# Last batch on a path of its own, and products of ones on TensorE behind 29 steps of the last batches

**Trace summary.** How to read it: one execution, slowest core, us unless ns; L and a number is a source line. 1 busy time by engine, 2 the same in 40 slices (tenths; PEclk the granted TensorE clock), 3 DMA queues, 4 the chain that set the end, 5 groups by cost and what they waited for, 6 DMA issues and landing times.

```text
span 409.7 us, 8312 instructions
## 1 busy us (share of the span) xinstructions
PE 335.8 (82%) x2744; PEld 253.4 (62%) x2744; DVE 237.0 (58%) x567; ACT 201.8 (49%) x543; POOL 194.5 (47%) x244
## 2 busy tenths in 40 slices
PE   6727598898999897999897888455477999999993
PEld 2414475675866665867676566343342999899882
DVE  3355826468889687798687783936147523223220
ACT  2411666867786686677787367141110523323320
POOL 5312634378495684684964628381013224324322
PEclk9566969989999899899999899855558999999997
DMA  8953382653847548457376203993601211111111
GB/s 245 319 123 89 91 192 67 157 111 86 191 139 175 123 133 198 92 155 199 64 202 159 104 25 109 376 380 107 206 22 29 76 40 32 58 47 38 53 48 40
DMA packets 36695, 52.25 MB, mean 128 GB/s; under 512 B 10495, under 2 KB 28744, under 8 KB 36390
## 3 DMA queue, kind: packets, MB, share of 16 engines
q1 hardware_dynamic: 28716, 34.78, 32.8%
q10 hardware_dynamic: 6288, 12.33, 9.1%
q0 software_dynamic: 1648, 4.59, 3.7%
HBM read 42.81 MB, written 9.31 MB: 127 GB/s over the span
## 4 chain that ended last, share of the span: by engine, by line
PE 50%; DVE 14%; DMA 12%; SPq 8%; POOL 6%; issue 6%; ACT 2%; POOLq 0%; DVEq 0%; ACTq 0%
PE ps L591 48%; DVE ps L1758 4%; DMA W<-d_q 4%; SPq L508 4%; DMA d_k<-W 3%; DMA d_q<-hold 2%; DMA W<-d_delta 2%; SPq L518 2%; PE ps L595 2%; SPq L489 1%; DVE W L1871 1%; POOL W L1518 1%; DVE hold L1655 1%; POOL W L1508 1%; DMA hold<-d_x,hold 1%
## 5 line engine op out<-in xcount | busy, mean ns | idle before, releaser
L591 PE MATMUL ps<-W 125*32 125x112 f32 (+2 forms) x1280 | 94.2, 273 | 29.6 <-DMA W<-d_q 12.1
L591 PEld LDWEIGHTS ps<-W 125*32 125x32 f32 (+2 forms) x1280 | 63.7, 128 | 55.6 <-issue 20.6
L1758 DVE TENSOR_REDUCE ps<-ps 112x2 f32<-112x750 f32 x64 | 60.5, 946 | 37.3 <-PE ps L591 36.2
L1225 ACT ACTIVATE W<-ps 125x448 f32<-125x448 f32 x96 | 50.3, 548 | 22.5 <-PE ps L591 21.7
L591 PE MATMUL ps<-hold,proj 128*128 128x128 f32 (+2 forms) x288 | 53.9, 336 | 2.5 <-ACT W L1153 2.0
L1399 ACT ACTIVATE hold<-ps,consts 128x128 f32<-128x128 f32 x88 | 25.0, 369 | 49.5 <-PE ps L591 49.5
L591 PEld LDWEIGHTS ps<-hold,proj 128*128 128x128 f32 x288 | 39.9, 199 | 10.5 <-issue 2.9
L1635 POOL DMA_INDIRECT out_x<-hold x11 | 16.3, 1480 | 56.3 <-DVE hold L2076 56.3
L1042 ACT ACTIVATE hold<-ps 128x224 f32<-128x224 f32 (+5 forms) x72 | 25.3, 354 | 32.9 <-PE ps L591 19.7
L1535 POOL TENSOR_TENSOR rstd<-ve,expo 112x1 f32<-112x1 f32 x24 | 15.0, 627 | 55.6 <-DVE ve L1658 55.6
L591 PE MATMUL ps<-W,hold 128*128 x176 | 40.9, 386 | 0.0
(11 more groups left out here) (168 smaller groups left out, 557.8 us busy)
## 6 DMA issues: line engine op xcount, KB each, us to landing
W<-in_L_ffn_W SPq DMA_DIRECT2D x10, 1024.0 KB, 12.4
W<-in_L_ffn_W ACTq DMA_DIRECT2D x6, 1024.0 KB, 5.2
d_k<-W SPq DMA_DIRECT2D x16, 281.2 KB, 3.6
W<-d_k SPq DMA_DIRECT2D x16, 281.2 KB
hold<-in_ctxT SPq DMA_DIRECT2D x8, 375.0 KB, 3.9
W<-d_k SPq DMA_DIRECT2D x16, 187.5 KB
W<-d_q SPq DMA_DIRECT2D x48, 56.0 KB, 3.1
d_x<-hold ACTq DMA_DIRECT2D x8, 224.0 KB, 2.9
```

The source lines that it names most:

```text
L591: return pe.matmul(o, lhsT=l, rhs=r, start=start, stop=stop, skip_group_check=True)
L1225: act.activation(pexp[g % 2][0:LT, t, :], pE[n % 2][0:LT, 0:HG * T], ACT.Exp).then_inc(exp_done, 1)
L1758: dve.tensor_reduce(mx[:, 2 * i:2 * i + 2], pS[0:T, :, 0:L], X, ALU.max).then_inc(mx_done, 1)
```

**Starting point.**

- time, median of 3: 411.93 us
- time of the profiled execution: 411.66 us
- its span: 409.7 us
- busy: TensorE, VectorE, ScalarE, GpSimd: 335.8, 237.0, 201.8, 194.5 us
- mean granted clock of TensorE: 0.883
- share of the chain that ended last: TensorE, VectorE, DMA, GpSimd: 50%, 14%, 12%, 6%

**Task.**

```python
x = x + attention(layernorm(x), ctx, ctx, tau, delta)          # 16 heads
h = bit_linear(layernorm(x), w1)                               # 1024 hidden
h = silu(depthwise_conv1d(h, conv_w, conv_b))                  # 3 taps along the rows
x = x + bit_linear(h, w2)                                      # act_quant: rounds to max |row| / 127
align = softmax(mask(layernorm(x) @ W_a @ ctx.T)) * gauss      # window of at most 36
x = x + tanh(concat([align @ ctx, layernorm(x)]) @ W_c.T)
xn = layernorm(x); logits = xn @ Wr + br                       # 8 experts
x = x + gate * (gelu(xn @ W1[e] + b1[e]) @ W2[e] + b2[e])      # e = argmax(logits), row by row
```

**Modification.** For the last batch (`END`), the three convolution steps `t_right`, `t_taps` and `t_conv` move from GpSimd to VectorE; the maximum over the hidden values and their quantisation are made in two halves, and the down product starts behind the first half; the two layer normalisations are made by VectorE from mean and reciprocal deviation, without the step that makes a bias on GpSimd and the activation on ScalarE; the half of the output product that doesn't need the attention weights is made ahead, into another bank (`pC`). `w_fill` puts 121 products of ones behind 29 steps of TensorE's queue, all after the last score maxima are taken.

```diff
-    LAST = 8
+    LAST = 7
+    END = B - 1
+        amc2 = prod2[:, 448:448 + T]
+        right2 = prod2[:, 0:M0 // 2 * T].rearrange("p (m t) -> p m t", t=T)
+        pC = ps[:, 0, :]
...
 # TensorE
+            def w_fill(b, ones):
+                if b in ones:
+                    pe.wait_ge(nm_ready, B)
+                    spin(ones[b])
 t_down(b):
                 for m in range(M0):
-                    last = mm(pZ[0:T, 0:D], hq[:, m, :], w2T[:, m, :], m == 0, m == M0 - 1)
+                    if b == END and m == M0 // 2:
+                        pe.wait_ge(hq_ready, b + 2)
+                    last = mm((pC if b == END else pZ)[0:T, 0:D], hq[:, m, :], w2T[:, m, :], m == 0, m == M0 - 1)
+            def u_wx(b):
+                if b == END:
+                    pe.wait_ge(nm_ready, B)
+                    pe.wait_ge(xn2T_sb, b + 1)
+                    for k in range(DC):
+                        mm(pC[0:T, 0:D], xn2T[:, k, :], WcT[:, DC + k, :], k == 0, False)
 u_wc(b):
+                if b == END:
+                    mm(pC[0:T, 0:D], alT[:, :], V2[b % 2][:, :], False, True).then_inc(wc_ps, 1)
+                    return
 u_xn3T(b):
-                if b <= 6:
+                if b <= 5:
                     pe.wait_ge(thx_ready, b + 2)
+                if b == 6:
+                    pe.wait_ge(alT_sb, 8)
...
                 t_h(i - 3, 0)
+                w_fill(i - 3, {7: 5})
                 a_scoresT(i - 2, 9)
+                w_fill(i - 2, {7: 2})
                 u_xn2T(i - 4)
+                w_fill(i - 4, {7: 1})
                 t_h(i - 3, 1)
+                w_fill(i - 3, {6: 3})
                 u_sc(i - 4)
+                w_fill(i - 4, {6: 9, 7: 6})
+                u_wx(i - 4)
                 a_scoresT(i - 2, 11)
+                w_fill(i - 2, {7: 5})
                 a_pv(i - 2, 2)
+                w_fill(i - 2, {7: 3})
                 a_pv(i - 2, 3)
+                w_fill(i - 2, {7: 1})
                 u_router(i - 6)
+                w_fill(i - 6, {4: 2, 6: 8, 7: 1})
                 u_alT(i - 4)
+                w_fill(i - 4, {6: 4, 7: 3})
                 u_xn3T(i - 5)
+                w_fill(i - 5, {4: 1, 5: 2, 6: 4, 7: 7})
                 t_amcT(i - 3)
+                w_fill(i - 3, {5: 1, 6: 3, 7: 9})
                 a_scoresT(i - 1, 0)
+                w_fill(i - 1, {7: 3})
                 a_scoresT(i - 1, 1)
+                w_fill(i - 1, {7: 1})
                 t_dg2(i - 3)
+                w_fill(i - 3, {6: 7, 7: 7})
                 a_scoresT(i - 1, 2)
+                w_fill(i - 1, {7: 2})
                 a_scoresT(i - 1, 3)
+                w_fill(i - 1, {7: 1})
                 t_down(i - 3)
+                w_fill(i - 3, {6: 5, 7: 15})
...
 # GpSimd, for which >= 2 of the last batch: no step for nmr
+                if b == END and which >= 2:
+                    pool.tensor_tensor(rstd[:, which, s], ve[:, which:which + 1], expo[0:T, :], ALU.pow).then_inc(ln_rs[which], 1)
+                    return
...
 # VectorE
+            def t_amax0(b):
+                if b == END:
+                    step(dve.tensor_reduce(amc2, th[:, 0:M0 // 2, :].rearrange("p m t -> p t m"), X, ALU.max, apply_absolute_value=True))
 t_amax(b):
+                if b == END:
+                    step(dve.tensor_reduce(amc[:, :], th[:, M0 // 2:M0, :].rearrange("p m t -> p t m"), X, ALU.max,
+                                           apply_absolute_value=True))
+                    tt(amc[:, :], amc[:, :], amc2, ALU.max).then_inc(amc_ready, 1)
+                    return
 t_hq(b, part):
+                if b == END:
+                    ms = slice(part * M0 // 2, (part + 1) * M0 // 2)
+                    step(tt(th[:, ms, :], th[:, ms, :], pZ[:, 128:128 + T].unsqueeze(1).to_broadcast([128, M0 // 2, T]), ALU.mult))
+                    ts(hq[:, ms, :], th[:, ms, :], MAGIC, MAGIC, ALU.add, ALU.subtract).then_inc(hq_ready, 1)
+            def u_ln(b):
+                if b == END:
+                    ts(xm[:, :], x2[:, :], mv[:, 2, 0:1], rstd[:, 2, b % 2:b % 2 + 1], ALU.subtract, ALU.mult).then_inc(xn2_ready, 1)
+            def u_ln3(b):
+                if b == END:
+                    ts(xall[:, b, 0:D], xall[:, b, D:2 * D], mv[:, 3, 0:1], rstd[:, 3, b % 2:b % 2 + 1], ALU.subtract, ALU.mult)\
+                        .then_inc(xn3_ready, 1)
 order of VectorE's queue in an iteration:
+                u_ln(i - 5)
                 a_max(i - 2, 1)
+                t_right(i - 4, 0)
                 t_h(i - 4, 1)
                 u_sc(i - 5)
+                t_taps(i - 4, 0)
+                t_conv(i - 4, 0)
                 u_al(i - 5)
                 u_lg(i - 7)
+                t_right(i - 4, 1)
+                t_taps(i - 4, 1)
+                t_conv(i - 4, 1)
                 t_silu(i - 4, 0)
+                t_amax0(i - 4)
                 t_silu(i - 4, 1)
                 t_amax(i - 4)
                 u_stats3(i - 5)
                 t_q2(i - 4)
+                u_ln3(i - 5)
                 t_x1(i - 3)
```

More of the change, by code:

```diff
@@ L176, in pixart_block @@
         prod = hb(128, DC, L)
+        prod2 = prod.rearrange("p k l -> p (k l)")
         ew = [hb(128, DC, WC) for i in range(2)]
@@ L606, in w_sum @@
             @batch
+            def w_fill(b, ones):
+                if b in ones:
+                    pe.wait_ge(nm_ready, B)
+                    spin(ones[b])
+            @batch
             def w_sum(b):
@@ L846, in u_xn2T @@
                 pe.wait_ge(xn2_ready, b + 1)
-                pe.wait_ge(x2_ready, b + 1)
+                if b <= 6:
+                    pe.wait_ge(x2_ready, b + 1)
+                if b == B - 1:
+                    pe.wait_ge(hq_ready, 8)
                 for k in range(DC):
@@ L1273, in u_ln @@
             def u_ln(b):
[L1275 to L1279, removed]
+                if b < END:
+                    act.wait_ge(ln_rs[2], b + 1)
+                    if b >= 1:
+                        act.wait_ge(xn2T_ps, b)
+                    act.activation(xm[:, :], x2[:, :], ACT.Identity, bias=nmr[:, 2, b % 2:b % 2 + 1],
+                                   scale=rstd[:, 2, b % 2:b % 2 + 1]).then_inc(xn2_ready, 1)
             @batch
@@ L1308, in u_thx @@
                     act.wait_ge(x3_ready, b)
-                act.activation(thx[:, :], pZ[0:T, 0:D], ACT.Tanh).then_inc(thx_ready, 1)
+                act.activation(thx[:, :], (pC if b == END else pZ)[0:T, 0:D], ACT.Tanh).then_inc(thx_ready, 1)
             @batch
             def u_ln3(b):
-                act.wait_ge(ln_rs[3], b + 1)
-                act.activation(xall[:, b, 0:D], xall[:, b, D:2 * D], ACT.Identity, bias=nmr[:, 3, b % 2:b % 2 + 1],
-                               scale=rstd[:, 3, b % 2:b % 2 + 1]).then_inc(xn3_ready, 1)
+                if b < END:
+                    act.wait_ge(ln_rs[3], b + 1)
+                    act.activation(xall[:, b, 0:D], xall[:, b, D:2 * D], ACT.Identity, bias=nmr[:, 3, b % 2:b % 2 + 1],
+                                   scale=rstd[:, 3, b % 2:b % 2 + 1]).then_inc(xn3_ready, 1)
             @batch
@@ L1798, in t_x1, with t_stats @@
                 tt(x1[b % 2][:, :], pX[0:T, 0:D], x0b[b % 2][:, :], ALU.add).then_inc(x1_done, 1)
+            @batch
+            def t_stats(b):
                 dve.wait_ge(x1_done, b + 1)
@@ L1842, in t_right @@
                     if half:
-                        dve.wait_ge(taps_added, 2 * b + 1)
+                        dve.wait_ge(cu_made, b + 1)
                     ms = slice(half * M0 // 2, (half + 1) * M0 // 2)
-                    dve.tensor_tensor(right, hs[:, ms, 2:2 + T], cw[:, ms, 2:3].to_broadcast([128, M0 // 2, T]), ALU.mult)\
+                    dve.tensor_tensor((right, right2)[half], hs[:, ms, 2:2 + T], cw[:, ms, 2:3].to_broadcast([128, M0 // 2, T]), ALU.mult)\
                         .then_inc(right_made, 1)
@@ L1854, in t_taps @@
                     ms = slice(half * M0 // 2, (half + 1) * M0 // 2)
-                    dve.tensor_tensor(th[:, ms, :], th[:, ms, :], right, ALU.add).then_inc(taps_added, 1)
+                    dve.tensor_tensor(th[:, ms, :], th[:, ms, :], (right, right2)[half], ALU.add).then_inc(taps_added, 1)
             @batch
@@ L1873, in t_amax @@
             @batch
+            def t_amax0(b):
+                if b == END:
+                    dve.wait_ge(g_made, 2 * b + 1)
+                    dve.wait_ge(cu_made, b + 1)
+                    step(dve.tensor_reduce(amc2, th[:, 0:M0 // 2, :].rearrange("p m t -> p t m"), X, ALU.max, apply_absolute_value=True))
+            @batch
             def t_amax(b):
@@ L1894, in t_hq @@
             def t_hq(b, part):
-                if part == 0:
+                if b == END:
+                    ms = slice(part * M0 // 2, (part + 1) * M0 // 2)
+                    if part == 0:
+                        dve.wait_ge(dg2_ps, b + 1)
+                        dve.wait_ge(f_ps, b)
```

(18 more changed lines are left out.)

**Effect.** The edit saved 1.5% of the run time.

The changed kernel takes 407.26 us (median of 4 runs, 406.38 to 408.17), the kernel before in the same comparison 412.76: a ratio of 0.985, with a 95% interval from 0.981 to 0.989. That is 5.5 us less, inside the range that was given (399.5 to 407.5) but at its upper end; 8.4 us were forecast.

The account below looks back on a forecast made before the run. From about 255 us one batch's chain of small steps sets the end, with TensorE mostly idle and its clock falling to 0.50. Savings of about 10 us, 1.8 charged against, net 8.4: 403.5 us, 399.5 to 407.5 in 8 of 10.

Parts of the forecast that it names:

- halved products: Other products on the last batches' chain, with the routing's own products of ones: about half their time lost, 3.5 us.
- The clock: TensorE from about 255 us on: if products of ones hold the clock, the chain's other products lose about half, 3.5 us.
- The output product: Last batch's output product of 3.18 us: only its first part stays, about 0.6 at the higher clock, 2.6 us less.
- The convolution: Last batch, GpSimd 268.04 to 276.59: four of six steps move to VectorE at about 0.6; 1.6 us off with split maximum.
- Quantising in halves: Last batch's chain: quantising in halves and overlapping the down product saves about 1.3 us.
- The two normalisations on VectorE: Last batch's two normalisations, without ScalarE and the bias step: about 0.5 us saved each.
- What the products of ones hold up: Overfilled TensorE gaps, and VectorE doing the last normalisation ahead of the routing's set-up: 1.8 us charged against the gain.
- The way to a slower kernel: Clock falls despite filling: some 80 products of 0.44 us precede real ones, end near 420 us; slower by over 0.5%: 0.08.

**Why the prediction was right in its direction, and too large.**

The main cause: with 121 products of ones in its gaps, TensorE kept its higher clock (granted 1.00 instead of 0.50) through the last batches, and the products on the chain to the routing took about half their time. The stretch from the sixth batch's down product to the end of the routing's counting fell from 65.4 to 59.6 us. Below, "the path alone" is the changed kernel without any of the 121, "the ones alone" the kernel before with the 121 and nothing else, and "the gap closed" the same with eleven more, ahead of the last batch's maximum. With the gap closed the clock stays up and the stretch is 61.4 us: the clock is worth 4.0 of the 5.8 us, net of what the products of ones hold up. The shorter path adds the other 1.8 at the higher clock.

The sum forecast these two the other way round. Its terms, 1.6 for convolution and maximum, 1.3 for quantising, 1.0 for two normalisations, 2.6 for the output product and 3.5 for halved products, add up to 10.0 us; less the 1.8 charged for what the products of ones hold up that is 8.2, where the prediction wrote 8.4. The output product took 3.18 us before, 1.73 with the gap closed and 0.68 in the changed kernel, so about 1.5 of its 2.6 belong to the clock and 1.1 to the path. Forecast were thus about 5.0 for the path and 3.2 for the clock; measured were 1.8 and 4.0.

**The clock.** The prediction had its gain under the condition that the products of ones hold the clock. The condition held, and the gain was somewhat larger than forecast (4.0 against 3.2 net). One product of ones took 0.44 us at the lower level (3.51 us for eight) and 0.22 at the higher (4.04 for eighteen). The Trainium skill, "TensorE: Matmul & The Clock Gate", Part 1 (The HAM clock gate), gives 426.7 and 215.7 ns between starts of such products of 512 columns at the two levels; these rows agree.

**The output product** (predicted: 2.6 us less, only its first part stays on the chain). Right for the product itself, 3.18 us to 0.68. From its start to the next transpose, with the second normalisation in between, it was 6.92 us before and 4.04 after, 2.9 less, where 3.1 were forecast for both. With the path alone this stage is 4.55, with the gap closed 5.47; so 1.4 us of it are the path's at the higher clock, nearly all that the path gives there.

**The convolution** (predicted: 1.6 us less with the split maximum, by moving from GpSimd to VectorE). This is the step that failed. From the transpose of the quantised rows to that of the maxima it was 14.90 us before and 14.86 with the shorter path and no products of ones; with the products of ones it was 14.10 on the longer path and 14.05 on the shorter. So the term measured 0.05 us or less at either clock, and 0.8 of the 0.85 us that the stage lost are the clock's. With everything but the move the stage was 13.73: the move by itself lost 0.3, about what the split maximum brought. The prediction also miscounted: eight steps stood on GpSimd, not six, and six of them moved, not four (three steps in two halves). It priced them on VectorE at 0.6 us, which five of the six took, but not what stands around them in one queue. VectorE of the changed kernel in order of time:

```profile
269.94 0.62 DVE L1906 TENSOR_TENSOR W<-W,consts 128x448 f32<-128x448 f32 x1
...
272.70 1.00 DVE L1916 TENSOR_TENSOR W<-W 128x448 f32<-128x448 f32 x1
273.80 0.62 DVE L1925 TENSOR_TENSOR W<-W 128x448 f32<-128x448 f32 x1
...
274.54 0.26 DVE L2036 SCALAR_TENSOR_TENSOR hold<-ps,tiny,hold 112x36 f32<-112x36 f32 x1
275.51 0.17 DVE L1712 TENSOR_TENSOR lgall<-ps,consts 112x8 f32<-112x8 f32 x1 [0.71 <-PE ps L596]
275.62 0.63 DVE L1906 TENSOR_TENSOR hold<-W,consts 128x448 f32<-128x448 f32 x1
276.35 0.63 DVE L1916 TENSOR_TENSOR W<-W,hold 128x448 f32<-128x448 f32 x1
```

and TensorE's product in between:

```profile
274.94 0.53 PE L596 MATMUL ps<-consts,hold 128*112 128x8 f32 x4 [0.89 <-DVE hold L2036]
```

The second half of the convolution (275.62) stands behind the fifth batch's router step (275.51), which waits for TensorE's product (274.94), which waits for the seventh batch's attention weights (274.54), which VectorE made only after the first half. GpSimd in the same stretch:

```profile
270.00 1.37 POOL L1549 TENSOR_TENSOR W<-W,consts 128x448 f32<-128x448 f32 x1
272.28 0.94 POOL L1549 TENSOR_TENSOR W<-W,consts 128x448 f32<-128x448 f32 x1 [0.91 <-DVE W L1712]
```

Where a step of VectorE ran beside one of GpSimd here, the one that started second was longer: GpSimd's at 270.00 took 1.37 us instead of 0.94 (VectorE's at 269.94 its usual 0.62), and VectorE's at 272.70 took 1.00 instead of 0.62 (GpSimd's at 272.28 its usual 0.94). The Trainium skill, "GPSIMD Engine Reference", section 1 (Specifications), says that GpSimd's interfaces to SBUF are shared with VectorE, with contention where VectorE's instruction has two SBUF inputs; both of VectorE's steps here have two, and the rows agree.

**Quantising in halves** (predicted: about 1.3 us with the overlapped down product). Half as much at the lower clock, 0.6, and 0.2 at the higher: from the maxima's transpose to the end of the down product 6.09 us before and 5.49 with the path alone, but 5.40 with the gap closed and 5.21 in the changed kernel. At the higher clock the half of the down product that is left saves 0.44 us (0.64 instead of 1.08), and VectorE's four half steps take 2.00 us where the two whole ones took 1.75.

**The two normalisations on VectorE** (predicted: 0.5 us each). Right for the one that can be read alone: from the end of the down product to the transpose behind it 3.39 us before (289.19 - 285.80), 2.84 with the path alone (291.56 - 288.72). In the changed kernel it is 3.08 (289.82 - 286.74), since the fifteen products of ones run past VectorE's data; with thirteen it is 2.84. The second is paid back in part: the routing's set-up on VectorE now waits for it, and the last stage took 5.45 us with the path alone, 5.02 before.

**What the products of ones hold up** (predicted: 1.8 us). About right, as far as it could be taken back: with 84 of them instead of 121 the part up to the last batch's quantised rows is 0.7 us shorter, and the part between the down product and the output product 0.65. The last stage, the counting, stays at 4.09 us, since VectorE's set-up ends that wait. The Trainium skill, "TensorE: Matmul & The Clock Gate", Part 2 (What happens when you issue a matmul), states that products stay in program order; the trace agrees: behind the maxima of the changed kernel, the next real product came behind nine products of ones at 283.63, where VectorE's data had been ready since 283.11.

**The way to a slower kernel** that was named, a clock that falls in spite of the filling, so that products of ones at 0.44 us stand in front of real ones. It didn't happen in the changed kernel, where the clock is 1.00 from 245 to 305 us. It did with the same products of ones on the longer path: 0.50 from 280 to 286 us, behind idle times of 0.94 and 1.04 us, and the stage there took 7.63 us, more than without any filling (6.09). Eleven more products of ones in these idle times kept the clock at 1.00 there and brought the stage to 5.40. That is why, in the traces, the two parts alone shorten the stretch by only 0.7 (path) and 1.4 us (ones): the path alone leaves the clock low, and the ones alone, in the numbers made for the shorter path, lose it on the way. The 0.7 us are small also because the clock of that one execution fell early, at about 252 us; from the last batch's quantised rows on, the path alone gave 3.1 us at the low clock.

What stays open: each kernel has one profiled execution, and that of the kernel before (411.66 us) was shorter than nearly all its others, so its 65.4 us may be less than usual. The kernel before also differs between comparisons: 412.76 us beside the changed kernel, 415.13 and 415.2 in the two later ones, where the whole change wasn't measured again. The gain of 5.5 us is that of the first comparison, and differences under about 0.5 us in a stage rest on single traces. How close the whole change is to losing the clock wasn't settled: the mean granted clock of its four executions is 0.931 to 0.948, and only the one with 0.946 has a trace. And the changed kernel takes the layer norm's statistics behind `t_x1` later in VectorE's order, for every batch, which no run separates from the rest of the path.

**What to carry to other kernels.**

Where TensorE waits in a chain of small steps, price the chain at the clock that its rows show, and see whether idle queue time can buy the higher one: the products of ones were worth 4.0 us here, the shortening of the path 1.8. Their number belongs to the gaps of one version of the path: on the longer path the same 121 lost the clock for 6 us, and nine of them then took 4.05 us instead of 2.1 in front of real work. So count them again from the new trace. Before moving work to a faster engine, read what its queue holds before and behind that place: the convolution, with steps of 0.6 us instead of 0.9 to 1.3, waited there for another batch's steps, and won nothing.

**What the runs showed of the hardware that had not been expected.**

The clock can fall although TensorE's gaps look the same. With 121 and with 84 products of ones, TensorE's idle times ahead of the last maximum are 0.89, 0.56 and 1.54 us and 0.88, 0.57 and 1.54; with 121 the clock stays at 1.00 and the next nine products of ones took 2.11 us, with 84 it is 0.50 from 284 to 286 us and the next six took 2.31.

It can also stay low while the records show TensorE busy all the time: with the path alone 5.00 of 5.00 us at 0.50 from 255 to 260 us.

A clock that holds lets a new gap appear. After the routing's eight products of ones, 1.89 us now, TensorE of the changed kernel is idle for 2.62 us (0.99 before), and in this execution the clock falls behind it (0.82 on the mean of 305 to 310 us), so that the 18 products of ones ahead of the expert stage took 5.73 us instead of 4.04. Here too the same gap had two outcomes: with 84 products of ones, and with the ones alone, it is 2.62 us as well and the 18 took 4.04. It cost little: from the end of counting to the first transpose of the expert stage it is 10.15 us (313.14 - 302.99), 9.97 before and 9.93 with 84.
